# Two-layer graph network with norms: edge sums by one-hot matmuls along a merge path instead of scans, scatters and a node stage

### What is the reference?

```python
def L0(x, efeat, src, dst):                       # one 16x16 matrix per edge
    ew  = (efeat @ W_e + b_e).reshape(E, 16, 16)
    msg = einsum('ei,eio->eo', x[src], ew)
    return segment_sum(msg, dst) / max(count(dst), 1) + bias

def rgcn(x, W, root, b):                          # 8 relations
    out = x @ root + b
    for r in range(8):
        mask = edge_type == r
        s, cnt = segment_sum(x[src]*mask, dst), segment_sum(mask, dst)
        out += (s / clip(cnt, 1)) @ W[r]
    return out

x1  = layernorm(x + L0(x, edge_attr, src, dst))
h   = relu(rgcn(x1, W1, root1, b1))               # 16 -> 32
out = layernorm(x1 + rgcn(h, W2, root2, b2))      # 32 -> 16
```

### What does the change do?

The program is rewritten but for its preparation. A tile is now 128 consecutive edges with the edges along the partitions; blocks have eight tiles. The nodes are cut into 98 windows of 1024 (128 partitions x 8 nodes), and the node table `acc` stays in SBUF: 98 windows x 8 nodes x 16 or 32 features per partition.

Each edge's message is spread over eight slots, one for each node of a row of eight, by a mask that also holds 1/count (`move`), and stored to a table in DRAM. Along a merge path of 342 steps (147 pairs of tiles, 98 single tiles, 97 changes of window) each step fetches one pair (later one tile) of these rows, whose number comes from a register, multiplies them by one-hot matrices that ScalarE makes (`hots`), and VectorE adds the 128 x 128 (middle pass: 128 x 256) result into the window, whose number also comes from a register. Steps go two at a time ("duos"); 122 duos of pairs run behind the blocks, 49 duos of single tiles after the last block. There are three such passes. `x`, the root products and the biases are put into the table ahead of the sums. After each of the first two passes the table is stored to DRAM and the next pass gathers its source rows there; the middle pass does the first layer norm for each gathered row and, window by window, for all nodes. The second layer norm runs in batches of seven windows in the last pass's tail. Loops are unrolled.

```diff
-            count_group(0, True, False)              # histogram, T tiles
-            with pe.Fori(1, T // HIST - 1) as g: ...
-            def scatter(j, i): ...                    # 392 indirect DMAs
-            def run_sums(layer, j, i, f): ...         # scans along the edges
-            over_chunks(dve, nodes, 4)                # node stage, on all engines
+            # GpSimd, for each of the three passes (49 blocks of 8 tiles)
+            def gather(got, table, to, t):
+                pool.indirect_dma_start(out=to, out_offset=None, in_=table,
+                    in_offset=bass.IndirectOffsetOnAxis(ap=src_col[:, t:t + 1], axis=0)).then_inc(got, 16)
+            for b in range(NB):
+                landed(R1, b)                         # block b - 4 has landed
+                above(pool, R1["x1"], b - 3)          # its buffer is free
+                for k in range(BT):
+                    gather(R1["got"][b % 4], d_u, got1[b % 4][:, k, :], BT * b + k)
+            # SyncE
+            def store(R, d_mov, mov, b):
+                sp.wait_ge(R["moved"], 2 * (b + 1))
+                sp.dma_start(d_mov[:, BT * b:BT * (b + 1), :], mov[b % 2][:, :, :]).then_inc(R["stored"][b % 2], 16)
+            def pick(R, d_mov, to, d, value):
+                n, slot = len(to), d % len(to)        # 4 slots
+                above(sp, R["summed"], d - n + 1)
+                for j in range(2):
+                    if d < PAIR_DUOS:
+                        sp.dma_start(to[slot][:, j, :, :], d_mov[:, bass.ds(value[j], 2), :]) \
+                          .then_inc(R["picked"][slot], 16)
+                    else:
+                        sp.dma_start(to[slot][:, j, 0:1, :], d_mov[:, bass.ds(value[j], 1), :]) \
+                          .then_inc(R["picked"][slot], 16)
+            # TensorE
+            def sums(R, to, d, cols):
+                slot, bank = d % len(to), ps_sum[d % 2]
+                pe.wait_ge(R["picked"][slot], 32 * (d // len(to) + 1))
+                pe.wait_ge(R["hot"], d + 1)
+                above(pe, R["added"], 2 * (d - 1))
+                for j in range(2):
+                    here = bank[:, cols * j:cols * (j + 1)]
+                    if d < PAIR_DUOS:
+                        pe.matmul(here, hot[d % NHOT][:, 2 * j, :], to[slot][:, j, 0, :], start=True, stop=False)
+                        mm = pe.matmul(here, hot[d % NHOT][:, 2 * j + 1, :], to[slot][:, j, 1, :], start=False, stop=True)
+                    else:
+                        mm = pe.matmul(here, hot[d % NHOT][:, j, :], to[slot][:, j, 0, :], start=True, stop=True)
+                mm.then_inc(R["summed"], 1)
+            # ScalarE: one-hot = relu(1 - |iota + key|)
+            def hot_keys(R, d): ...                   # 4 (2) Abs of 128x128
+            def hot_ones(R, d): ...                   # 1 Relu of 128x512 (128x256)
+            # VectorE
+            def add_duo(R, d, cols, value, first_window):
+                dve.wait_ge(R["summed"], d + 1)
+                for j in range(2):
+                    above(dve, R["added"], 2 * d + j)
+                    here = acc[:, bass.ds(value[j], cols)]
+                    dve.tensor_tensor(here, here, ps_sum[d % 2][:, cols * j:cols * (j + 1)], ALU.add) \
+                       .then_inc(R["added"], 1)
+            def add_duos(R, cols, duos, each=None):
+                value = None
+                for d in duos:
+                    if d % 2 == 0 or value is None:   # up to 4 registers from SBUF
+                        value = registers(ENG.DVE, row, d - d % 2, (NW - 1) * cols)
+                    add_duo(R, d, cols, value[2 * (d % 2):2 * (d % 2) + 2], None)
+            def move(R, to, q, mask, msg, f):         # 4 tiles x 8 slots x f
+                dve.tensor_tensor(to[b % 2][:, h:h + 4, :].rearrange("p t (c f) -> p t c f", c=C),
+                                  over_last(mask[:, 4 * q:4 * q + 4, :], f),
+                                  msg.rearrange("p (t f) -> p t f", t=4).unsqueeze(2).to_broadcast([P, 4, C, f]),
+                                  ALU.mult).then_inc(R["moved"], 1)
+            # the middle pass on VectorE
+            for b in range(NB + 3):
+                center1(b + 1)
+                if b < NB:
+                    outer1(2 * b)                     # 4 tiles x 8 relations x 16
+                move1(2 * b - 2)
+                window_center(b)                      # b < 25: norm of 4 windows
+                squares1(b + 1)
+                if b < NB:
+                    outer1(2 * b + 1)
+                move1(2 * b - 1)
+                window_squares(b)
+                rows1(b + 1)
+                window_rows(b)
+                if b > 2:
+                    add_duos(R1, F1, duos_of(b - 3))
+            add_duos(R1, F1, TAIL)
+            # the middle pass on TensorE: turn1 (8 transposes a block), message1 (8 products of 32 columns),
+            # roots1 (4 transposes, 8 products of 256 columns, b < 25), sums
+            # SyncE after the last block, and before the next pass
+            tail_picks(R1, d_mov1, pick1, UW, store_h)
+            sp.wait_ge(R1["table_out"], 16 * UBATCH)
```

More of the change, by code:

```diff
@@ L46, in bass_gnn_resnorm @@
     E = src.shape[0]
-    T = -(-E // (P * 2 * K)) * 2 * K
+    ROWS = 98
+    T = 4 * ROWS
     EP = P * T
[L49 to L60, removed]
+    NB = T // BT
+    NQ = T // 4
+    NW = N // WIN + 1
+    NODES = NW * WIN
+    NSING = NW
@@ new lines, in bass_gnn_resnorm, with tile_of_step, duos_of @@
+    NPAIR = (T - NSING) // 2
+    NG = NPAIR + NSING
+    NS = NG + NW - 1
+    PAIR_STEPS = NPAIR + NW - 1
+    assert E <= EP and T % BT == 0 and 2 * NPAIR + NSING == T and P < NPAIR and NS % 2 == 0 and PAIR_STEPS % 2 == 0
+    DUOS = NS // 2
+    PAIR_DUOS = PAIR_STEPS // 2
+    LAST_ROWS = (N - (NW - 1) * WIN) // C
+    assert LAST_ROWS * C + (NW - 1) * WIN == N
+    F0, F1 = C * FEAT, C * HID
+    def tile_of_step(s):
+        return 2 * s + 1 if s < NPAIR else min(s + NPAIR + 1, T - 1)
+    def duos_of(b):
+        return [d for d in range(PAIR_DUOS) if tile_of_step(2 * d + 1) // BT == b]
@@ L169, in bass_gnn_resnorm @@
-        steps = [step_halves[s // (HIST // 2)][:, s % (HIST // 2), :] for s in range(HIST)]
+        bias_row = sb("bias_row", [P, FEAT])
+        b1_row = sb("b1_row", [1, C, HID])
+        b2_row = sb("b2_row", [1, C, FEAT])
+        tab = sb("tab", [65, NS + 2], I32)
+        key_a = sb("key_a", [P, NS])
+        key_b = sb("key_b", [P, NS])
+        src_col = sb("src_col", [P, T], I32)
+        cdig = sb("cdig", [P, T])
+        rel = sb("rel", [P, T, REL], BF16)
+        mask1 = sb("mask1", [P, T, C])
@@ new lines, in bass_gnn_resnorm @@
+        acc = sb("acc", [P, NW * F1])
+        turned = [sb(f"turned{j}", [P, 512]) for j in range(2)]
+        NHOT = 4
+        hot = [sb(f"hot{j}", [P, 4, P]) for j in range(NHOT)]
+        UP = NW * F0
+        acc_up = acc[:, UP:2 * UP]
+        xs_ring = 16
+        xs = acc_up[:, 0:xs_ring * BT * FEAT].rearrange("p (k f) -> p k f", f=FEAT)
+        at = xs_ring * BT * FEAT
+        mask0 = acc_up[:, at:at + T * C].rearrange("p (t c) -> p t c", c=C)
+        relp = acc_up[:, at + T * C:at + T * (C + REL)].rearrange("p (t r) -> p t r", r=REL)
@@ L210, in bass_gnn_resnorm @@
[L210 to L219, removed]
@@ new lines, in bass_gnn_resnorm, with sb1 @@
+        with ExitStack() as mid:
+            def sb1(name, shape, dt=F32):
+                return mid.enter_context(nc.sbuf_tensor(name, shape, dt))
+            got1 = [sb1(f"got1{j}", [P, BT, FEAT]) for j in range(4)]
+            sq1 = sb1("sq1", [P, BT, FEAT])
+            x1e = [sb1(f"x1e{j}", [P, BT, FEAT]) for j in range(2)]
+            stat1 = sb1("stat1", [P, 4, BT])
+            outer = [sb1(f"outer{j}", [P, 4, REL * FEAT]) for j in range(2)]
+            mov1 = [sb1(f"mov1{j}", [P, BT, F1]) for j in range(2)]
+            NPICK1 = 4
+            pick1 = [sb1(f"pick1{j}", [P, 2, 2, F1]) for j in range(NPICK1)]
+            uw = [sb1(f"uw{j}", [P, DW, F0]) for j in range(2)]
+            sqw = sb1("sqw", [P, DW * F0])
+            x1w = [sb1(f"x1w{j}", [P, DW, F0]) for j in range(2)]
+            statw = sb1("statw", [P, 4, DW * C])
+            x1t = sb1("x1t", [P, 512])
@@ new lines, in bass_gnn_resnorm, with round_sems @@
+        count_turned = sem("count_turned")
+        count_read = sem("count_read")
+        table_in = sem("table_in")
+        table_summed = sem("table_summed")
+        table_made = sem("table_made")
+        rel_made = sem("rel_made")
+        rel_stored = sem("rel_stored")
+        rel_in = sem("rel_in")
+        rel_turned = sem("rel_turned")
+        masks_made = sem("masks_made")
+        def round_sems(n, single, fours="", pairs="", picks=4):
+            s = {m: sem(f"r{n}_{m}") for m in ("hot_abs hot summed added moved " + single).split()}
+            s.update({m: sems(f"r{n}_{m}", 2) for m in ("stored " + pairs).split()})
```

(248 more changed lines are left out.)

1734 lines of the change are left out of this document (740 added, 994 removed).

### Where does the old version spend its time?

How to read it: one execution, slowest core, us unless ns; L and a number is a source line. 1 busy time by engine, 2 the same in 40 slices (tenths; PEclk the granted TensorE clock), 3 DMA queues, 4 the chain that set the end, 5 groups by cost and what they waited for, 6 DMA issues and landing times. The chain is left out here.

```text
span 2528.3 us, 19236 instructions
## 1 busy us (share of the span) xinstructions
PE 1015.2 (40%) x3888; PEld 683.3 (27%) x3888; DVE 1199.4 (47%) x1819; ACT 448.4 (18%) x854; POOL 1680.4 (66%) x1666
## 2 busy tenths in 40 slices
PE   6973454544525445445431221122212221123776
PEld 4751121211204445445420000000000000012665
DVE  8988767677743343343322221222122221223997
ACT  6960010100002112122110000000000000001443
POOL 3005777777757777777757777777777777773553
PEclk9986778787765555555555555555555555556887
DMA  5872111111101111011111111111111111106772
GB/s 157 280 220 56 20 20 20 20 20 20 18 10 18 17 17 21 17 17 21 17 34 30 32 25 30 30 31 26 30 30 31 28 29 30 31 21 163 195 186 70
DMA packets 111117, 132.05 MB, mean 52 GB/s; under 512 B 50621, under 2 KB 88212, under 8 KB 108234
## 3 DMA queue, kind: packets, MB, share of 16 engines
q1 hardware_dynamic: 57984, 105.56, 14.8%
q0 software_dynamic: 50608, 26.05, 6.8%
q10 hardware_dynamic: 2504, 0.23, 0.1%
HBM read 69.72 MB, written 65.17 MB: 53 GB/s over the span
## 5 line engine op out<-in xcount | busy, mean ns | idle before, releaser
L575 POOL DMA_INDIRECT got<-edge_sum,idx x784 | 771.0, 983 | 248.2 <-issue 245.5
L575 POOL DMA_INDIRECT got<-node_x_last,idx x392 | 384.7, 981 | 257.4 <-issue 257.4
L735 PE MATMUL ps_m<-w,turned 128*128 128x512 f32 (+1 forms) x616 | 400.7, 808 | 266.1 <-DVE prod_both L1322 219.1
L587 POOL DMA_INDIRECT node_sums<-node_rows,sidx x392 | 390.1, 995 | 119.4 <-issue 119.4
L725 PE MATMUL ps_turn<-ident,padded 128*128 128x128 f32 x224 | 49.7, 363 | 768.4 <-ACT padded L962 768.4
L1463 DVE TENSOR_TENSOR hsum<-arena,got 128x448 f32<-128x448 f32 x28 | 17.9, 638 | 569.7 <-DMA got<-edge_sum,idx 569.7
L735 PEld LDWEIGHTS ps_m<-w,turned 128*128 128x128 f32 x616 | 151.1, 262 | 489.0 <-DVE prod_both L1322 304.3
L1329 DVE TENSOR_REDUCE part_sum<-prod_both 128x64 f32<-128x1024 f32 (+1 forms) x224 | 279.8, 1270 | 0.0
L725 PEld LDWEIGHTS ps_turn<-ident,padded 128*128 128x128 f32 x224 | 36.5, 190 | 802.2 <-issue 416.1
L772 PE MATMUL ps_m<-w,turned 128*128 128x64 f32 x784 | 179.5, 414 | 0.0
L772 PEld LDWEIGHTS ps_m<-w,turned 128*128 128x128 f32 x784 | 176.3, 332 | 8.2 <-issue 7.8
(11 more groups left out here) (189 smaller groups left out, 1720.4 us busy)
## 6 DMA issues: line engine op xcount, KB each, us to landing
node_sums<-fill SPq DMA_DIRECT2D x50, 448.0 KB
arena<-node_sums SPq DMA_DIRECT2D x20, 1120.0 KB
got<-edge_sum,idx POOLq DMA_INDIRECT x784, 2.4
got<-node_x_last,idx POOLq DMA_INDIRECT x392, 2.4
edge_sum<-rows SPq DMA_DIRECT2D x28, 224.0 KB, 2.0
old<-edge_sum SPq DMA_DIRECT2D x28, 224.0 KB, 2.6
node_sums<-node_rows,sidx POOLq DMA_INDIRECT x392, 2.1
node_x_last<-arena SPq DMA_DIRECT2D x2, 2975.0 KB
```

The costliest lines, as they stand in the source:

```text
L575: pool.indirect_dma_start(out=to[j][:, t, :], out_offset=None, in_=table, in_offset=bass.IndirectOffsetOnAxis(ap=idx[j][:, t:t + 1], axis= ...
L587: pool.indirect_dma_start(out=d_nodes[:, :], out_offset=bass.IndirectOffsetOnAxis(ap=sidx[j][:, t:t + 1], axis=0), in_=node_rows[j][:, t, ...
L735: mm = pe.matmul(ps_msg[g % 2][:, cols * t:cols * (t + at_once)], turns[:, g * P:(g + 1) * P], w[:, t:t + at_once, :], start=True, stop=True)
```

### How long did it take before?

| what | value |
|---|---|
| median of 3 runs | 2530.09 us (2520.55 to 2530.53) |
| span of the profiled execution | 2528.3 us |
| GpSimd busy | 1680.4 us (66%) |
| VectorE busy | 1199.4 us (47%) |
| TensorE busy | 1015.2 us (40%) |
| ScalarE busy | 448.4 us (18%) |
| moved by DMA | 132.05 MB, mean 52 GB/s |

### What was predicted before the run?

The prediction took GpSimd's issue of indirect transfers to bound the kernel where the change acts. Setup, three passes and tails, 60 + 565 + 660 + 565 + 300, gave 2,150 us, taken as 2,080 for better-overlapping tails, range 1,780 to 2,360.

### Did it help?

New time over old: 1.0786, so slower.

The change made the kernel slower: 2726.51 us median of 3 runs (2723.14 to 2727.04) against 2530.09 us, a ratio of 1.0786 with a 95% interval of 1.076 to 1.0812. The forecast was 2,080 us.

The account below looks back on a forecast made before the run.

Parts of the forecast that it names:

- the price of a product: TensorE, middle pass: a product of 256 columns estimated at 0.40 us, half of the 0.81 us of 512 columns.
- 660 us for the middle pass's blocks: Middle pass: 13.5 us a block of eight tiles, with VectorE waiting in order, 660 us in all.
- the forecast's sum of 2,150 us: Whole kernel: 60 + 565 + 660 + 565 + 300 = 2,150 us, before the cut to 2,080.
- The last pass, 565 us: Last pass's blocks: 5 us of multiply and reduce a block, plus moves and adds, near the gathers' pace, 565 us.
- The tails and the setup: After each pass's gathers, 49 steps of two singles, about 2 us each, 100 us a pass; some 60 us of setup.
- the 70 us that the forecast took off for better overlap: Tails after the gathers: they may overlap better, so 2,080 us was taken in place of 2,150.
- the forecast range: Whole kernel's time: 1,780 to 2,360 us around the predicted 2,080 us.
- The histogram stage: Stage removed but for some 60 us of setup: 150 us of 209 saved.
- scatters and node stage: Removed from the path: 392 scatters, near 500 us, and the node stage, 253 us.
- The first pass's blocks: First pass: 5 us of multiply and reduce a block, plus moves and adds, near the gathers' pace, 565 us.
- 1.28 us a gather: GpSimd's indirect transfers: 983 ns each plus 0.32 us of idle time put down to issue, about 1.28 us on average.
- The way to slower that it named: Merge steps: fetch, product and add chain instead of overlapping; at 5 us a step, 2,630 us with setup; slower 0.12.

### Why was the prediction wrong?

**Main cause of the loss.** The change moved the root products out of a separate node stage into TensorE's in-order stream, ahead of each block's merge products, and added every bias as a product of one row with one row. With only these bias rows left out the kernel took 2436.6 us, faster than the 2530 us before (ratio 0.963) and 290 us less than with them: without them the change would have been a gain. With three quarters of the root and bias products left out in the middle pass, and 15 of 16 in the last, it took 2405.4 us.

**The step that failed: the price of a product.** The prediction took 0.40 us for an f32 product of 256 columns, half of the 0.81 us that a group of 128x512 products showed before. But 0.81 us is the mean of a record: that group's 616 records are two for each of 308 products, 400.7 / 308 = 1.30 us a product at the clocks that the old stages had, so 0.40 us was far too low for such clocks; it is near the truth only at full clock. Measured after the change, a product of 256 columns took 0.43 us at a granted clock of 1.0, 0.85 at 0.50, and 1.15 at 0.50 where products of 128 rows and of one row alternate.

**The step that follows from it: 660 us for the middle pass's blocks.** They took 953 us, 293 more: half of the 575 us between the forecast's sum of 2,150 us and the measured span. The prediction assumed 13.5 us for every block. The 25 blocks with root products took 24.6: their eight root and bias products stand in the chain with 9.4 us, where the price above gives 3.2, and with their transposes and copies the whole root part takes 11.6. That the blocks without root products took 14.1 us, close to 13.5, is luck: their merge products alone hold 7.2 us of the chain, where ten at 0.40 us would hold 4, and with idle products that raise the clock to 1.00 these blocks took 10.6.

**The last pass, 565 us.** It took 672 (421 + 251): the sum had no term for root products there at all, and 25 blocks took 16.8 us where the others kept near the gathers' pace at 10.5. With the bias rows left out the 25 took 10.4.

**The tails and the setup.** Setup took 85 us, not 60. The tails took 450 us (112, 133 and 205), not 300, and the 70 us that the forecast took off for better overlap were not there. TensorE waited 159.8 us for fetches in them, and the last one holds the second norm, for which the sum had no term. No run changed the work of the tails, so their cause is read from the trace and not shown.

**The clock.** The prediction took TensorE's cost at one clock, though the old edge stages already ran at granted clocks of 0.50 to 0.77. Idle products in TensorE's waits brought 2538.7 us, 188 less with more work, nearly all of it in the middle pass, where the clock rose. Most root and bias products out and idle products in gave 2224.6 us; the savings add, so work and clock are two costs, and the time then lies within the forecast range. Leaving out every second merge product saved 126 us where its busy time promised about 240: the granted clock sank further, from 0.59 to 0.53 and from 0.70 to 0.64 in the blocks with root products.

**What held.** The histogram stage gave 124 us where 150 were forecast, and scatters and node stage did go. GpSimd's pace sets the last pass once TensorE has little to do there. The first pass's blocks took 565 us as forecast, but only in part for the reason given, the gathers' pace: GpSimd began its last gather there at 542 us, the blocks ran to about 650, and VectorE was busy for 428 of the 565 us and waited 70 us for TensorE's message products. So that number is luck in part. The prediction's 1.28 us a gather should be 1.30 by its own row; nothing hangs on it. The way to slower that it named (fetch, product and add of each step in one chain, 2,630 us) is not what made the loss: in the middle pass's blocks with root products the merge products run back to back, fetches do not hold them up, and the DMA share is 0.34. It is nearer the truth in the tails, with their 159.8 us of waiting for fetches. Order was not the cause either: with merge products ahead of root products the kernel took 2695.1 us.

**Still open.** Why the clock of the last pass did not rise with the idle products there; how far the three tails can shrink; and what the kernel takes with the biases added in another way, which was not tried (leaving them out changes the output).

### What carries over to other kernels?

Before a figure from a profile becomes a price, divide the group's busy time by the products that the code issues, not by the records, and read the granted clock beside it. Count every product in TensorE's stream as full price, a one-row bias too, and add biases where an engine already touches the tile. When work is moved from a stage of its own into the stream of another, ask which engine ends the wait there: here it was TensorE, not the gathers, for all blocks of the middle pass and half of those of the last.

### What did the runs show of the hardware?

- An f32 product appears as two records: 1464 records for 732 merge products. At a granted clock of 1.0, 256 columns took 0.43 us, which at 2.4 GHz is 1,030 clocks, about four a column. The Trainium skill, page "FP8 and Floating Point Precision", section "TensorE Precision Notes", counts four passes for true FP32; the trace agrees.
- Where an f32 product of 128 rows and one of a single row alternate, each of 256 columns takes 1.15 us in place of 0.85 at the granted clock of 0.50, and 0.63 in place of 0.43 at 1.00. With the single rows left out, two products of 128 rows took 2.07 us in a row.
- The clock can take back what less work saves: with the second merge product of each pair gone it sank from 0.70 to 0.64 in the last pass's blocks with root products, and TensorE was busy for 372 us with 1304 records, as long as with 1482 before.
